# Thirteen chunks of gathers instead of twelve ahead of the first scatter-add

**Profile.** The page is one execution under the profiler, slowest core; times in us unless marked ns, Lnnn a source line. Parts: engine busy times, 40 slices in busy tenths (PEclk is TensorE's granted clock), DMA queues, the critical chain, the costliest instruction groups (busy, mean ns, idle before and its releaser), DMA issues. The chain is left out here.

```text
span 881.0 us, 13548 instructions
## 1 busy us (share of the span) xinstructions
PE 645.9 (73%) x3490; PEld 506.4 (57%) x3490; DVE 612.0 (69%) x2092; ACT 484.4 (55%) x1404; POOL 724.3 (82%) x544
## 2 busy tenths in 40 slices
PE   0667866677886856788756785768409999999996
PEld 0557865666775755677655684758205444544453
DVE  5574966666676666667555563656348999999995
ACT  0545644454455445445443452433117999999997
POOL 7777888888888888888888878877659999999993
PEclk9986667666667588666665556566659999999999
DMA  7996544444444444444443444342253555554532
GB/s 247 416 406 169 105 85 87 76 75 72 86 86 86 86 77 73 73 85 87 85 86 51 85 71 65 52 69 15 10 158 115 187 182 182 181 182 170 186 114 114
DMA packets 76096, 106.47 MB, mean 121 GB/s; under 512 B 36978, under 2 KB 55938, under 8 KB 74242
## 3 DMA queue, kind: packets, MB, share of 16 engines
q1 hardware_dynamic: 40416, 94.75, 32.1%
q0 software_dynamic: 34496, 9.96, 15.6%
q10 hardware_dynamic: 1122, 1.04, 0.4%
HBM read 61.92 MB, written 43.79 MB: 120 GB/s over the span
## 5 line engine op out<-in xcount | busy, mean ns | idle before, releaser
L442 POOL DMA_INDIRECT sums<-arena x196 | 313.9, 1602 | 71.3 <-issue 57.9
L428 POOL DMA_INDIRECT arena<-in_table,arena x196 | 193.0, 984 | 59.7 <-issue 50.9
L912 PE MATMUL ps<-arena 128*128 128x196 bf16 x784 | 129.3, 354 | 93.5 <-ACT arena L500 93.3
L925 PEld LDWEIGHTS ps<-arena 128*128 128x128 f32 x980 | 172.4, 267 | 12.3 <-DVE arena L754 3.6
L912 PEld LDWEIGHTS ps<-arena 128*128 128x128 bf16 x784 | 107.7, 142 | 107.4 <-ACT arena L500 99.8
L925 PE MATMUL ps<-arena 128*128 128x49 f32 x980 | 166.0, 343 | 3.5 <-DVE arena L754 3.5
L500 ACT ACTIVATE arena<-arena 128x512 bf16<-128x512 int32 x196 | 129.7, 712 | 26.4 <-DMA arena<-in_attr 14.0
L565 ACT ACTIVATE arena<-ps,rs 128x48 f32<-128x48 f32 x624 | 125.4, 376 | 0.2 <-DVE arena L846 0.2
L507 ACT ACTIVATE arena<-ps,arena 128x512 bf16<-128x512 f32 x49 | 33.6, 686 | 152.5 <-PE ps L870 152.5
L700 DVE SCALAR_TENSOR_TENSOR arena<-arena 128x128 f32<-128x128 int32 x196 | 99.8, 546 | 0.0
L683 DVE SCALAR_TENSOR_TENSOR ps<-arena,ps 128x196 f32<-128x196 f32 x196 | 74.6, 421 | 33.8 <-PE ps L912 33.6
(11 more groups left out here) (105 smaller groups left out, 1095.8 us busy)
## 6 DMA issues: line engine op xcount, KB each, us to landing
sums<-xc SPq DMA_DIRECT2D x14, 1372.0 KB
out<-arena SPq DMA_DIRECT2D x45, 408.0 KB, 2.4
xc<-in_x SPq DMA_DIRECT2D x44, 408.0 KB, 4.5
arena<-in_src_row SPq DMA_DIRECT2D x49, 256.0 KB, 3.3
arena<-sums SPq DMA_DIRECT2D x45, 220.5 KB, 2.7
arena<-sums SPq DMA_DIRECT2D x45, 196.0 KB, 2.5
arena<-in_attr SPq DMA_DIRECT2D x49, 80.0 KB, 4.0
arena<-in_table,arena POOLq DMA_INDIRECT x196, 4.0
```

The source lines that it names most:

```text
L428: pool.indirect_dma_start(tg[r][:, t, :], None, table, bass.IndirectOffsetOnAxis(ap=cols[:, g:g + 1], axis=0)).then_inc(s_tg[r], 16)
L442: pool.indirect_dma_start(sums, bass.IndirectOffsetOnAxis(ap=idx[r][:, t:t + 1], axis=0), agg[q][:, t, :], None, compute_op=ALU.add).then_ ...
L912: last = mm(p_look[g][:, b * ZW:(b + 1) * ZW], above[f % 2][:, k, t * P:(t + 1) * P], zdiff[:, k, :], start=(k == 0), stop=(k == ZK - 1))
L925: last = mm(p_agg[:, k * S:(k + 1) * S], mk[:, o:o + P], rhs[:, t, :], start=(t == k), stop=(t == C - 1))
```

**Starting point.**

- time, median of 3 runs: 882.7 us (882.35 to 883.19)
- the profiled execution's own time: 882.79 us
- its span: 881.0 us
- GpSimd busy, 120 to 300 us: 146.20 of 180 us
- GpSimd busy, 300 to 480 us: 146.16 of 180 us
- VectorE busy, 120 to 300 us: 119.21 of 180 us
- TensorE busy, 120 to 300 us: 129.28 of 180 us, granted clock 0.66
- TensorE busy, 650 to 881 us: 210.98 of 231 us, granted clock 0.97
- DMA engines' mean busy share, 0 to 69 us: 0.93
- the same, 120 to 300 us: 0.44

**Computes.**

```python
# called with edge_index = stack([src, dst])
gate = silu(edge_attr @ W1.T + b1) @ W2.T + b2
ei, ej = emb[atom_z[src]], emb[atom_z[dst]]
gate = gate + sum(ei * (ej @ adaptW.T), axis=-1, keepdims=True)
cw = where(distances < 6.0, 0.5 * (cos(pi * distances / 6.0) + 1.0), 0.0)
mj = node_mult[dst]
msg = gate * h[dst] * (cw * mj)[:, None]
agg = segment_sum(msg, src, num_segments=N)
tot = segment_sum(mj, src, num_segments=N)
x = h + agg / clip(tot, 1e-08, None)[:, None]
y = layernorm(x) * gamma + beta
out = layernorm(h + y)
```

**Modification.** The constant AHEAD goes from 12 to 13, one more than there are buffers. GpSimd issues 52 gathers in front of the first scatter-adds, and 144 instead of 148 behind them, spread over the same 45 rounds. The gathers of chunk 12, the 13th, wait for the message of chunk 0.

```diff
 TG = 12
-AHEAD = 12
+AHEAD = 13
 TAIL = 4
```

**Effect.** About level: a run takes 0.41% less time than it did.

The kernel with 13 chunks of gathers in front took 879.71 us (median of five runs, 877.08 to 880.71) against 882.7 us before, 3.0 us faster by the medians. The ratio taken over all the runs is 0.9959 with a 95% interval of 0.9940 to 0.9978; by their means the change is worth 3.6 us (879.15 against 882.79), and the interval spans about 1.9 to 5.3 us. The profiled execution took 880.43 us with a span of 878.6 us (before 882.79 and 881.0), so its trace shows 2.4 us of the difference.

What follows compares the result with a forecast made beforehand. GpSimd was taken to set the pace up to the last scatter-add. The loop gives back 5.0 us, the first scatter-add starts 2.0 us later, net 3.0 us: 882.7 - 3.0 = 879.7 us, range 878.5 to 881.6.

Steps and rivals of the forecast that it cites:

- The wait would close and the first scatter-add move back by only 2.0 us: Before the first scatter-add: four gathers, 5.0 us, fill the 3.27 us wait; it starts at 71.1 us, 2.0 us later.
- The loop would give back 5.0 us, for a net of 3.0 us: Loop behind the first scatter-add: 144 gathers instead of 148, 5.0 us less; minus 2.0 us, net 3.0 us.
- No gather would wait for a message: Gathers need messages one chunk further on, but VectorE leads: chunk 1's at 49.1 us, chunk 3's at 76.3 us.
- The end of the loop would only move forward: Last two rounds with gathers keep three and four; the tail only moves forward, normalization starts 3.0 us earlier.
- The strongest way to a slower kernel: Four more three-gather loop rounds each show a 2.5 us landing wait, adding 10 us: about 889.7 us; slower 0.05.

**Why the prediction was right.**

It forecast 879.7 us and 879.71 us was measured. The agreement to 0.01 us is luck, since the five runs spread over 3.6 us and their mean is 3.6 us, not 3.0, below that of the kernel before; the mechanism is what the rows bear out.

The main cause: GpSimd, which sets the pace up to the last scatter-add, stood still for 3.27 us before its first scatter-add until the zeroing DMAs had landed, and four gathers that it would otherwise have issued inside the loop now run in that wait. With the four extra gathers kept until the zeroing had landed, and everything else of the change left in, the kernel took 882.46 us against 883.04 us for the kernel before in the same series, so most of the gain was gone; the 0.6 us left is within the uncertainty, which reaches from none to 2.3 us.

- The wait would close and the first scatter-add move back by only 2.0 us: it moved by 2.33 us, from 69.06 to 71.39 us, with 0.30 us of issue left in front of it; 0.27 us of the 2.33 stem from the 48th gather, which itself began later in this execution (65.11 instead of 64.84 us). Right.
- The loop would give back 5.0 us, for a net of 3.0 us: chunk 45's scatter-adds began 3.22 us earlier and the last scatter-add 3.24 us earlier, so the loop gave back about 5.6 us (2.33 + 3.24). Right for the net: the 0.3 us more that went in and the 0.6 us more that came back mostly cancel.
- No gather would wait for a message although each needs one chunk more: VectorE's messages for chunks 1 and 3 began at 48.47 and 75.84 us, and no gather waited for one. Right.
- The end of the loop would only move forward: true for the sum, not for its parts. Against the kernel before, the waits for scatter-adds to land rose from 10.1 to 13.1 us, and the busy time of issuing scatter-adds fell from 313.9 to 311.2 us, so two changes of about 3 us nearly cancelled, which the prediction did not foresee. One new wait of 1.44 us appeared inside the loop and the wait before chunk 46 grew from 2.53 to 4.19 us; on the other side one scatter-add issue of 3.15 us became one of 1.55 us.
- The strongest way to a slower kernel, which the prediction called unlikely, was that the four more rounds with three gathers instead of four would show the landing of the scatter-adds before them, up to 10 us. The added landing waits were 3.0 us, and only 1.44 us of them is a new wait behind a round that went from four gathers to three (chunk 38's). What makes single landings late (4.19 us where 2.5 us is usual) stays open.

Two more runs agree that the wait is the limit. With a 14th chunk in front the kernel took 880.4 us, no better than with 13, where no wait was left to fill. With one more zeroing DMA the wait before the first scatter-add grew to 7.60 us, and the step from 12 to 13 chunks was then worth 4.5 us (886.53 to 882.02 us) where it had been 3.0, a difference that the spread of the runs leaves uncertain.

**What to carry to other kernels.**

When one engine sets the pace of a stage, its idle time before its first dependent instruction is worth at most its length in work moved there from behind: the gain here agreed with the wait less one issue gap, and more work in front brought nothing. To price such a move, read the engine's timeline at the wait, add up the issue spacing of what is moved in, and look for the first wait it may newly meet (here the buffer reuse, which the messages had released long before). To test it, keep the move but put it behind the wait.

**What the runs showed of the hardware.**

An indirect DMA occupies GpSimd for its issue only: a gather mostly took 0.95 us there at 1.25 us spacing, and the profile's page of the kernel after gives a median of 4.2 us from issue to landing. The Trainium skill, "Perfetto Trace Analysis", section "DMA Instruction — SWDGE (GPSIMD)", says that the profiled end of such an instruction is the end of descriptor writing, not of data movement. The trace agrees that it isn't the end of the data movement; what it is the end of, no row here shows. Gathers were issued at this pace even while the DMA engines were busy with the zeroing (mean busy share 0.93 up to 69 us in the kernel before).

A scatter-add issue usually takes 1.55 to 1.6 us, but 3.15 us in the kernel before, at 623.45 us, where a VectorE operation of 1.86 us over 128x1632 values, with two inputs in SBUF, had begun 0.13 us earlier. The kernel with the extra gathers behind the wait (3.13 us) and the one with 12 chunks and one more zeroing (3.05 us) show the same, 0.15 and 0.23 us behind the start of that operation. After the change the two didn't overlap, and the issue took 1.55 us. With 13 chunks and one more zeroing the scatter-add began 0.02 us behind that operation and took 1.55 us, as if nothing were in its way.

That last case fits the others once shorter operations of VectorE are looked at. Line 700 has two inputs in SBUF and runs four times for each chunk. Here, in the kernel before, a scatter-add begins 0.24 us behind such an operation, and another one at the same time as one:

```profile
91.79 0.75 DVE L700 SCALAR_TENSOR_TENSOR arena<-arena 128x512 f32<-128x512 int32 x1
92.03 1.99 POOL L442 DMA_INDIRECT sums<-arena  x1 [0.30 <-issue]
...
120.27 0.75 DVE L700 SCALAR_TENSOR_TENSOR arena<-arena 128x512 f32<-128x512 int32 x1
120.27 1.54 POOL L442 DMA_INDIRECT sums<-arena  x1 [0.31 <-issue]
```

In that kernel 11 scatter-adds began within 0.01 us of the start of an operation of line 700, and each took 1.54 to 1.56 us. Of those that began 0.12 us or more behind one with at least 0.2 us of it left, all took longer (1.63 to 1.99 us) and ended 1.40 to 1.49 us after the operation did; the one of 3.15 us ended 1.42 us after its operation (626.60 and 625.18 us). So in these rows the later of the two waited, and the one that began together with the operation didn't. The Trainium skill, "SBUF — State Buffer", section "SBUF: two separate sides", describes a port pair that VectorE and GpSimd share as an exclusive lock, held by whichever begins first and taken by a VectorE operation with two SBUF inputs only against a GpSimd operation that reads SBUF; the scatter-adds that began later agree with such a block. No run here varied the operations to test it, and none shows what the issue of a scatter-add reads.
